# Gated cross-attention and routed experts on one core: routing of the first eight tiles moved into the attention loop, extra matmuls in TensorE's gaps, clears and constants moved to ScalarE

## The chip, the cores and the metric

The kernel runs on 1 core of one Trainium2 chip. The time is device microseconds of one execution, from which a median over several executions is taken. The profile is one execution taken by the hardware profiler; its times count from the first instruction of its span. Engines are named as in the profile: PE (TensorE matmul), PEld (its weight load), DVE (VectorE), ACT (ScalarE), POOL (GpSimd), SP (SyncE, which here only issues DMAs).

## The reference, cut to what matters

32 sequences of 64 tokens with 128 channels. A windowed cross-attention with 16 heads of 8 channels is added to x through a tanh gate; then each token is normalised, a router picks 2 of 8 experts for it, and the experts' outputs, weighed by a softmax over the two logits, are added through a second gate.

```python
x = x + tanh(g_xattn[0]) * xattn(layernorm(x), ctx, ctx, wq, bq, wk, bk, wv, bv, wo, bo)
def ffn(x, Wr, br, Wg, Wu, Wd):                    # E = 8 experts, K = 2, D = 128, H = 512
    topk_logits, topk_idx = top_k(x @ Wr + br, 2)
    gates = sum(one_hot(topk_idx, 8) * softmax(topk_logits)[..., None], -2)
    for e in range(8):
        out += gates[..., e:e+1] * ((silu(x @ Wg[e]) * (x @ Wu[e])) @ Wd[e])
x = x + tanh(g_ffn[0]) * ffn(layernorm(x), Wr, br, Wg, Wu, Wd)
```

## The kernel before, in words

The 2048 tokens are 16 tiles of 128 tokens (NT = 16), in four quarters of four tiles. The order on each engine is written out by hand in the block of that engine, and semaphores tie the engines together; no scheduler moves anything.

**Start.** SP loads tokens and context by quarters. DVE normalises quarter 0 (`norm_stats`, `norm_scale`, `norm_apply`: 4 instructions of L966, which write XN), writes a constant column into VB (L977), and then does the statistics of the other three quarters, with one scale for all (L943, L949, L951 to L959). POOL clears the four staging buffers in QE (one of 128 x 2048 at L428, three at L464) between the masks it builds, and issues the first two experts' weight loads only after that. PE transposes and projects each quarter to keys, queries and values; ACT and DVE evict them as a high and a low half in 16 bits. SP writes those out to `parts` and reads them back in another layout (`load_stack`, L365) into QE and KS.

**Attention.** For each tile t, `lead(t + 2)` and then `follow(t)` are issued on each engine. On PE, `lead` computes scores, of which DVE takes row maxima (`MX`, L1080, two instructions); `follow(t)` turns the output of tile t - 3 (`turn_output`), computes the transposed scores, turns the maxima of the next tile (`max_rows`), multiplies probabilities and values of tile t - 1 (`products`) and projects tile t - 3 (`project`, LAG = 3). ACT takes the exponentials (L621, two a tile). DVE divides (`normalise`, L1091 and L1092) and forms X2 = x + gate * attention (`after_attention`, L1016, L1019). On the side ACT and POOL split expert weights into two 16-bit halves (`high_halves`, `low_halves`).

**Routing.** The first eight tiles are batch 0, the last eight batch 1. A batch is normalised again (`norm_scale`, `norm_apply` into XN2), turned on PE (`turn_normed`), evicted by ACT (`normed_out`), multiplied with the router's weights (`route`, 4 matmuls a quarter); DVE picks the two experts (`choose`, 14 small instructions), PE counts how many tokens come before (`count`), DVE makes the row numbers (`places`). `expert_rows` (L1034 to L1036) makes the rows that are sent. POOL writes the expert number pattern into them (`iota`, L480, one a quarter, at the odd tiles 9, 11, 13 and 15) and then sends 32 scatters of 128 rows each to `routed` (L502), 16 a batch: batch 0 waits for `places(0)`, batch 1 for `places(1)`. In batch 0, `choose(0)` stands on DVE in tile 15 ahead of `normalise(14)`, and on PE `count(0)` stands behind the last `project`; `places(0)` follows the loop.

**Experts.** When all 32 scatters have landed, SP reads 39 tiles of 128 rows (L399) and PE, DVE and ACT run them in a pipeline (`ffn_step`); POOL scatters each tile's result (L514). At the end the results are read back, weighed and added, and written out.

## Time and profile before

| | |
|---|---|
| median of 3 runs | 326.42 us (316.84, 326.42, 327.44) |
| the profiled execution | 318.42 us, span 316.6 us |
| busy: PE, DVE, ACT, POOL | 212.8, 191.9, 155.4, 134.9 us |
| mean granted TensorE clock | 0.778 |

The page also has the span in 40 slices of 7.9 us (busy tenths; PEclk is the granted clock in tenths):

```profile
PE   0267859999994985545300048999999999999300
DVE  2998658344779516559650006777777777777246
ACT  1144616546882571011100006888888888888231
POOL 7960005554785242017777700333434343434311
PEclk9997975556996576555555559999999999999855
```

A column is a moment. Start and projections take the first 5 columns, attention columns 6 to 18, and around column 21 only POOL works: these are the scatters. From column 24 on the experts run, and the last two are the way out. Idle time of an engine is read together with what released it; the rows below have that in brackets.

### The profile page before, as it was taken

The numbers are of one execution on the slowest core, as the hardware profiler recorded it, in microseconds if no ns is written. First come the engines' busy times: TensorE is split into PE (matmuls) and PEld (weight loads), VectorE is DVE, ScalarE is ACT, GpSimd is POOL, SyncE is SP. The second block draws the span as 40 slices with busy tenths as digits, with TensorE's granted clock in tenths as the row PEclk, the third lists the DMA queues.
The fourth block names the chain that finished last, engine by engine and source line by source line (L and its number), as shares of the span: only waits on it lengthen the run. The fifth ranks groups of instructions, "written<-read, shape, count | busy, mean of one in ns | idle before, by whom it ended". The sixth has DMA issues, their size and how long they took to land.

```text
span 316.6 us, 6813 instructions
## 1 busy us (share of the span) xinstructions
PE 212.8 (67%) x2359; PEld 152.7 (48%) x2359; DVE 191.9 (61%) x506; ACT 155.4 (49%) x313; POOL 134.9 (43%) x163
## 2 busy tenths in 40 slices
PE   0267859999994985545300048999999999999300
PEld 0134537777882775424200014666666666666200
DVE  2998658344779516559650006777777777777246
ACT  1144616546882571011100006888888888888231
POOL 7960005554785242017777700333434343434311
PEclk9997975556996576555555559999999999999855
DMA  5654854968243000001132112111211111100084
GB/s 136 171 150 166 232 104 149 257 189 186 91 150 127 2 2 0 2 0 50 51 97 80 50 47 63 43 51 37 58 52 40 54 46 46 37 21 27 1 281 116
DMA packets 39152, 27.43 MB, mean 87 GB/s; under 512 B 16700, under 2 KB 36032, under 8 KB 39120
## 3 DMA queue, kind: packets, MB, share of 16 engines
q1 hardware_dynamic: 33792, 16.42, 19.5%
q0 software_dynamic: 4192, 10.51, 10.6%
q8 instruction: 20, 0.33, 0.4%
q10 hardware_dynamic: 1136, 0.08, 0.2%
q14 instruction: 12, 0.10, 0.1%
HBM read 17.07 MB, written 10.38 MB: 87 GB/s over the span
## 4 chain that ended last, share of the span: by engine, by line
PE 43%; DVE 22%; POOL 10%; ACT 10%; issue 7%; DMA 6%; SPq 1%; POOLq 0%; DVEq 0%; ACTq 0%
PE bank L682 35%; POOL routed L502 9%; DVE QE L1182 5%; ACT QE L645 4%; DVE QE L1172 4%; PE bank L898 4%; ACT QE L641 4%; PE bank L722 2%; DMA VB<-expert_out 2%; DMA X<-in_x_dram 2%; DVE C L1190 2%; DVE XN L966 1%; PE bank L764 1%; DVE MX L1080 1%; DVE stats L943 1%
## 5 line engine op out<-in xcount | busy, mean ns | idle before, releaser
L514 POOL DMA_INDIRECT expert_out<-QE,XG x39 | 40.7, 1042 | 76.7 <-DVE QE L1178 71.9
L682 PE MATMUL bank<-WE,XGT 128*128 x234 | 58.1, 385 | 0.9 <-DVE XGT L1163 0.9
L649 ACT ACTIVATE QE<-bank 128x512 f16<-128x512 f16 x78 | 45.9, 589 | 7.1 <-PE bank L898 7.0
L469 POOL TENSOR_TENSOR WE<-WS,WE 128x512 f16<-128x512 f32 x16 | 19.5, 1221 | 57.9 <-ACT WE L599 57.8
L502 POOL DMA_INDIRECT routed<-QKX,pos x32 | 31.7, 990 | 28.4 <-DVE pos L1065 19.0
L641 ACT ACTIVATE QE<-bank 128x512 f32<-128x512 f32 x39 | 23.3, 598 | 40.8 <-PE bank L682 38.8
L682 PE MATMUL bank<-WE,QE 128*128 x312 | 32.1, 246 | 0.7 <-DVE QE L1178 0.7
L1182 DVE TENSOR_TENSOR QE<-QE 128x512 f16<-128x512 f32 x39 | 27.0, 692 | 8.9 <-ACT QE L645 7.7
L1172 DVE TENSOR_TENSOR QE<-QE,bank 128x512 f32<-128x512 f32 x39 | 26.8, 688 | 8.7 <-ACT QE L641 8.6
L682 PEld LDWEIGHTS bank<-WE,XGT 128*128 128x128 f16 x234 | 21.5, 99 | 20.7 <-issue 2.4
L868 PE MATMUL bank<-ident,XG 128*128 128x128 f16 x78 | 10.8, 221 | 29.8 <-DMA XG<-routed 29.8
L682 PE MATMUL bank<-VB,P 128*64 128x18 f32 x512 | 24.9, 247 | 8.7 <-DVE C L1016 8.7
L1163 DVE COPY XGT<-bank 128x256 f16<-128x256 f16 x39 | 11.4, 291 | 30.2 <-PE bank L868 30.2
L682 PEld LDWEIGHTS bank<-VB,P 128*64 128x64 f32 x512 | 23.3, 186 | 11.6 <-issue 10.9
L898 PE MATMUL bank<-ident,QE 128*128 128x128 f16 x312 | 24.2, 220 | 5.0 <-DVE QE L1182 2.7
L868 PEld LDWEIGHTS bank<-ident,XG 128*128 128x128 f16 x78 | 7.6, 99 | 39.2 <-DMA XG<-routed 29.9
L621 ACT ACTIVATE P<-bank 128x512 f32<-128x512 f32 x32 | 19.0, 598 | 15.3 <-PE bank L682 14.9
L645 ACT ACTIVATE QE<-QE 128x512 f16<-128x512 f32 x39 | 24.5, 627 | 3.5 <-DVE QE L1172 3.5
L587 ACT ACTIVATE xT<-bank 64x128 f32<-64x128 f32 x32 | 8.7, 271 | 33.8 <-PE bank L722 33.6
L682 PEld LDWEIGHTS bank<-WE,QE 128*128 128x128 f16 x312 | 23.9, 98 | 2.3 <-issue 1.0
L1080 DVE TENSOR_REDUCE MX<-bank 128x8 f32<-128x512 f32 x32 | 20.5, 683 | 5.3 <-PE bank L682 5.3
L898 PEld LDWEIGHTS bank<-ident,QE 128*128 128x128 f16 x312 | 17.5, 98 | 9.7 <-DVE QE L1182 9.0
(159 smaller groups left out, 365.2 us busy)
## 6 DMA issues: line engine op xcount, KB each, us to landing
parts<-QKX SPq DMA_DIRECT2D x28, 128.0 KB, 3.4
XG<-routed SPq DMA_DIRECT2D x39, 64.5 KB, 1.8
WS<-in_L_ffn_Wg_dram POOLq DMA_DIRECT2D x8, 256.0 KB, 3.1
WS<-in_L_ffn_Wu_dram POOLq DMA_DIRECT2D x8, 256.0 KB, 3.5
WS<-in_L_ffn_Wd_dram POOLq DMA_DIRECT2D x8, 256.0 KB, 5.0
KS<-parts SPq DMA_DIRECT2D x4, 512.0 KB
VB<-expert_out SPq DMA_DIRECT2D x4, 512.0 KB, 5.5
QE<-parts SPq DMA_DIRECT2D x16, 96.0 KB
```

The costliest lines, as they stand in the source:

```text
L469: pool.tensor_tensor(gate_or_up(e, k, 1), WS[:, e % 2, k, :], gate_or_up(e, k, 0), ALU.subtract)
L502: pool.indirect_dma_start(out=routed[:, :], out_offset=bass.IndirectOffsetOnAxis(ap=pos[:, k, t:t + 1], axis=0), in_=XHL[q][:, k, j, :], i ...
L514: pool.indirect_dma_start(out=expert_out[:, :], out_offset=bass.IndirectOffsetOnAxis(ap=XG[:, u, 2 * D:XW].bitcast(I32), axis=0), in_=YS[: ...
L621: act.activation(P32[:, t % 2, 512 * rp:512 * rp + 512], bank[2 + rp][:, :], ACT.Exp).then_inc(s_exp[rp], 1)
L641: act.activation(SG[:, s % 2, :], bank[s % 2][:, :], ACT.Silu).then_inc(s_silu, 1)
L645: act.activation(HH[:, s % 2, 0, :], HF[:, s % 2, :], ACT.Copy).then_inc(s_hh, 1)
L649: return act.activation(HT[:, p, k, :], bank[4 + p][:, :].bitcast(F16)[:, H * k:H * k + H], ACT.Copy)
L682: return pe.matmul(o, a, b, start=start, stop=stop, skip_group_check=True)
L898: tr = pe.transpose(bank[4 + p][:, :].bitcast(F16)[:, at:at + P], HH[:, p, k, P * hc:P * hc + P], ident16[:, :])
L1080: last = dve.tensor_reduce(MX[:, t % 2, 4 * rp:4 * rp + 4, :].rearrange("p v b -> p (v b)"), bank[rp][:, :].rearrange("p (n k) -> p n k", ...
L1172: dve.tensor_tensor(HF[:, p, :], SG[:, p, :], bank[2 + p][:, :], ALU.mult).then_inc(s_h, 1)
L1182: dve.tensor_tensor(HH[:, p, 1, :], HF[:, p, :], HH[:, p, 0, :], ALU.subtract).then_inc(s_hl, 1)
```

## The change

1. **Clears and constants.** The clears of staging buffers 1 to 3 go from POOL to ACT (two after the first eviction of context, one after that of WO), and the constant columns of VB from DVE to ACT.
2. **Router of batch 0, earlier.** The aggregation of statistics is done tile by tile in `after_attention`. The scale of batch 0 stands in tile 11 (`norm_batch`), ahead of `normalise`; quarter 0 is normalised by ACT, quarter 1 by DVE in tile 12. PE turns both in tile 12 and multiplies with the router's weights in tile 13; DVE makes the rows of quarter 0 in tile 13, chooses in tile 14, and makes the rows of quarter 1 and the places in tile 15; PE counts in tile 15. POOL's four `iota` stand at tiles 8 to 11. The last three outputs are turned, projected and added with no routing between them.
3. **Batch 1.** ACT normalises quarter 3 beside DVE's quarter 2; DVE evicts quarter 3's turned tile.
4. **Extra matmuls** (`keep_warm`): 128 x 128 by 512, of a constant with itself, into a bank that nothing reads: 8 behind the scores of tile 0, 4 behind those of tile 1, 16 ahead of batch 1's turning, 20 ahead of the experts.

```diff
@@ SP
-                sp.wait_ge(s_zeros, q + 1)
+                if q == 0:
+                    sp.wait_ge(s_zeros, 1)
+                else:
+                    sp.wait_ge(s_cleared, q)
@@ POOL
-            for q in range(1, NQ):
-                pool.memset(stacks[q], 0.0).then_inc(s_zeros, 1)
-                if t >= NT // 2 and t % 2:
-                    q = (t - NT // 2) // 2
+                if NT // 2 <= t < NT // 2 + NQ:
+                    q = t - NT // 2
@@ ACT
+            for b in (0, 1):
+                act.activation(VB[:, :, :, 9 * b + 8], half_b[:, b:b + 1].unsqueeze(2).to_broadcast([P, NT, HEADS]), ACT.Copy)
+            def clear(q):
+                act.activation(stacks[q].rearrange("p (a n) -> p a n", n=P),
+                               ones_f[:, :].unsqueeze(1).to_broadcast([P, 16, P]), ACT.Copy, scale=0.0).then_inc(s_cleared, 1)
...
+            def norm_apply(q, n):
+                act.wait_ge(s_norm, n + 1)
+                for t in range(4 * q, 4 * q + 4):
+                    last = act.activation(XN2[:, t, :], X2[:, t, :], ACT.Identity, scale=nt[:, t:t + 1], bias=nb[:, t:t + 1])
+                last.then_inc(s_xn2[q], 1)
...
@@ PE
+            def keep_warm(at, n):
+                for _ in range(n):
+                    mm(at[:, :], ones_b[:, :], ones_b[:, :].unsqueeze(1).to_broadcast([P, 4, P]), True, True)
+                if t == 0:
+                    pe.wait_ge(s_lo, 3 * (NQ - 1))
+                    keep_warm(bank[4], 8)
                 if t == 1:
-                    pe.wait_ge(s_lo, 3 * (NQ - 1))
                     max_rows(0)
+                    keep_warm(bank[4], 4)
...
+                if t == NT - 4:
+                    turn_normed(0)
+                if t == NT - 3:
+                    route(0, 0)
+                    route(0, 1)
+                if t == NT - 1:
+                    count(0)
                 if t > 0:
                     products(t - 1)
                 if t >= LAG:
                     project(t - LAG)
-                if t == NT - 3:
-                    turn_normed(0)
-                if t == NT - 2:
+                if t == NT - 4:
                     turn_normed(1)
-                if t == NT - 1:
-                    route(0, 0)
-                    route(0, 1)
...
-            count(0)
+            pe.wait_ge(s_x2, NT - 1)
+            keep_warm(bank[5], 16)
...
+            pe.wait_ge(s_sent, 16 * (K * NT - LAST))
+            keep_warm(bank[5], 20)
@@ DVE
-            for b in (0, 1):
-                last = dve.tensor_copy(VB[:, :, :, 9 * b + 8], half_b[:, b:b + 1].unsqueeze(2).to_broadcast([P, NT, HEADS]))
+            def norm_batch(n):
+                ts = tiles(BATCHES[n])
+                dve.wait_ge(s_mv, ts.stop)
+                norm_scale(ts)
+                dve.scalar_tensor_tensor(out=nb[:, ts], in0=mv[:, ts, 0], scalar=-1.0, in1=nt[:, ts],
+                                         op0=ALU.mult, op1=ALU.mult).then_inc(s_norm, 1)
...
+                if t == NT - 5:
+                    norm_batch(0)
+                if t == NT - 4:
+                    norm_apply(XN2[:, 4:8, :], X2, 1, s_xn2[1])
+                if t == NT - 3:
+                    dve.wait_ge(s_ids, NQ)
+                    expert_rows(0)
+                if t == NT - 2:
+                    choose(0)
                 if t == NT - 1:
-                    choose(0)
+                    expert_rows(1)
+                    places(0)
...
+            norm_batch(1)
+            norm_apply(XN2[:, 8:12, :], X2, 2, s_xn2[2])
             expert_rows(2)
+            dve.wait_ge(s_x2t, NQ)
+            dve.tensor_copy(XN2T[:, 1, :], xt_bank[3][:, :]).then_inc(s_x2ev[3], 1)
             expert_rows(3)
             choose(1)
```

Two places in the order of the instructions show what the prediction speaks of. The first is DVE at the end of the attention loop, before, from `normalise(14)` to the places of batch 0 (RS and O are `normalise`, C and stats `after_attention`, pos the row numbers that POOL's scatters wait for):

```order
L1091 RECIPROCAL RS<-bank 128x16
L1092 TENSOR_TENSOR O<-bank,RS 128x8x2x8
L1016 SCALAR_TENSOR_TENSOR C<-bank,tg,X 128x128
L1019 BN_STATS stats<-C 128x6
L1057 TENSOR_TENSOR rank<-bank,ebase 128x64
L1060 TENSOR_TENSOR le<-oh,rank 128x64
L1061 TENSOR_REDUCE posf<-le 128x8
L1060 TENSOR_TENSOR le<-oh,rank 128x64
L1061 TENSOR_REDUCE posf<-le 128x8
L1065 CAST pos<-posf 128x2x8
L1016 SCALAR_TENSOR_TENSOR C<-bank,tg,X 128x128
```

Now, the same engine from the rows of quarter 1 (QKX) in tile 15:

```order
L1088 CAST QKX<-X 128x4x128
L1089 TENSOR_TENSOR QKX<-X,QKX 128x4x128
L1090 COPY QKX<-QKX 128x4x256
L1111 TENSOR_TENSOR rank<-bank,ebase 128x64
L1114 TENSOR_TENSOR le<-oh,rank 128x64
L1115 TENSOR_REDUCE posf<-le 128x8
L1114 TENSOR_TENSOR le<-oh,rank 128x64
L1115 TENSOR_REDUCE posf<-le 128x8
L1119 CAST pos<-posf 128x2x8
L1145 RECIPROCAL RS<-bank 128x16
L1146 TENSOR_TENSOR O<-bank,RS 128x8x2x8
L1060 SCALAR_TENSOR_TENSOR C<-bank,tg,X 128x128
```

The row numbers of batch 0 now stand ahead of `normalise(14)`, with two divisions and four updates of X2 behind them instead of two updates.

The second place is PE behind the last tile's scores, now (P is the probabilities, WO the projection, ones_b the constant of the extra matmuls):

```order
L710 MATMUL bank<-ohb,ones_b 128x8
L710 MATMUL bank<-VB,P 64x18 x16
L710 MATMUL bank<-WO,xT 128x128
L755 MATMUL bank<-ident,O 64x128 x2
L710 MATMUL bank<-VB,P 64x18 x16
L710 MATMUL bank<-WO,xT 128x128
L755 MATMUL bank<-ident,O 64x128 x2
L710 MATMUL bank<-WO,xT 128x128
L755 MATMUL bank<-ident,O 64x128 x2
L710 MATMUL bank<-WO,xT 128x128
L710 MATMUL bank<-ones_b 128x512 x16
L771 MATMUL bank<-ident,X 128x128 x8
```

The count (ohb) is ahead of the last two `products`; before, it stood where the 16 extra matmuls are now.

## Rows read from the trace of the kernel before

**Rows 1.** Windows of the span: start:end, length, busy (count) by engine, PEclk, DMA share, GB/s

```profile
49.77:77.04 27.27, 27.27 (x390) 21.14 (x389) 14.53 (x28) 13.58 (x34) 16.31 (x21) 0.50 0.73 188
77.04:93.88 16.84, 16.84 (x396) 13.57 (x395) 11.20 (x37) 14.13 (x36) 11.74 (x17) 1.00 0.39 112
141.00:181.00 40.00, 6.43 (x41) 5.82 (x41) 18.11 (x81) 2.69 (x4) 30.73 (x31) 0.50 0.20 63
```

**Rows 2.** The chain that ended last, its shares by line

```profile
by line: PE bank L682 35.0%; POOL routed L502 9.4%; issue 7.2%; DVE QE L1182 4.7%; ACT QE L645 4.3%; DVE QE L1172 4.2%; PE bank L898 4.1%; ACT QE L641 3.6%; PE bank L722 1.9%; DMA VB<-expert_out 1.9%; DMA X<-in_x_dram 1.6%; DVE C L1190 1.6%
```

**Rows 3.** Timeline, start: from, length, engine, line, tiles, count, idle before and releaser

```profile
9.41 0.60 ACT L560 ACTIVATE cT<-bank 128x512 f32<-128x512 f32 x1 [0.57 <-PE bank L694]
11.63 5.58 POOL L464 MEMSET QE<- 128x2048 f32 x3
12.03 3.44 DVE L966 TENSOR_SCALAR XN<-X,mv,nt 128x128 f32<-128x128 f32 x4
15.38 2.32 DVE L977 COPY VB<-half_b 128x256 f32<-128x256 f32 x2
24.11 1.12 DVE L966 TENSOR_SCALAR XN<-X,mv,nt 128x128 f32<-128x128 f32 x4
```

**Rows 4.** Timeline, attention from its second tile

```profile
40.36 1.29 DVE L1080 TENSOR_REDUCE MX<-bank 128x8 f32<-128x512 f32 x2
41.70 0.39 PE L682 MATMUL bank<-mask_q,query_id 64*128 64x512 bf16 x2 [2.58 <-DVE MX L1080]
43.72 0.61 PE L682 MATMUL bank<-mask_q,query_id 64*128 64x512 bf16 x2 [1.18 <-DVE MX L1080]
50.65 2.66 DVE L1102 TENSOR_TENSOR X<-X,bias_row 128x2048 f32<-128x2048 f32 x1
56.43 0.61 PE L682 MATMUL bank<-mask_q,query_id 64*128 64x512 bf16 x2
73.90 0.60 PE L682 MATMUL bank<-mask_q,query_id 64*128 64x512 bf16 x2
92.01 0.39 PE L682 MATMUL bank<-mask_q,query_id 64*128 64x512 bf16 x2
```

**Rows 5.** Timeline, tiles 11 to 14

```profile
93.88 0.60 ACT L621 ACTIVATE P<-bank 128x512 f32<-128x512 f32 x1 [0.32 <-PE bank L682]
100.15 0.61 PE L682 MATMUL bank<-mask_q,query_id 64*128 64x512 bf16 x2 [4.72 <-DVE MX L1080]
119.07 0.43 DVE L1034 CAST QKX<-X 128x512 f16<-128x512 f32 x1 [6.49 <-POOL QKX L480]
120.26 1.26 DVE L1036 COPY QKX<-QKX 128x1024 f16<-128x1024 f16 x1
```

**Rows 6.** Timeline, routing, its first and last instructions

```profile
128.36 0.23 DVE L1043 TENSOR_TENSOR lg<-bank,br_b 128x64 f32<-128x64 f32 x1 [4.25 <-PE bank L682]
131.59 0.16 DVE L1050 TENSOR_TENSOR m<-m 128x8 f32<-128x8 f32 x1
139.31 0.22 DVE L1057 TENSOR_TENSOR rank<-bank,ebase 128x64 f32<-128x64 f32 x1 [3.31 <-PE bank L682]
141.05 1.04 POOL L502 DMA_INDIRECT routed<-QKX,pos  x1 [19.01 <-DVE pos L1065]
157.97 0.15 DVE L1065 CAST pos<-posf 128x16 int32<-128x16 f32 x1
```

**Rows 7.** The scatters' line, and the longest of them

```profile
L502 POOL DMA_INDIRECT routed<-QKX,pos x32: 967/971/1220, 141.1 to 181.2; - x32
148.95 1.22 POOL L502 DMA_INDIRECT routed<-QKX,pos  x1 [0.30 <-issue]
```

**Rows 8.** Timeline, the experts' first two tiles on PE

```profile
186.21 0.39 PE L868 MATMUL bank<-ident,XG 128*128 128x128 f16 x2 [29.84 <-DMA XG<-routed]
187.06 2.71 PE L682 MATMUL bank<-WE,XGT 128*128 x6 [0.47 <-DVE XGT L1163]
190.35 1.47 PE L682 MATMUL bank<-WE,XGT 128*128 x6 [0.47 <-DVE XGT L1163]
```

More of the change, by code:

```diff
@@ L187, in flamingo_gated_block @@
         XGT = sb("XGT", [P, 2, 2, P], F16)
+        stacks = [QE[:, q].rearrange("p g s r t -> p (g s r t)").bitcast(F32) for q in range(NQ)]
         QEall = QE[:, :].rearrange("p v g s r t -> p (v g s r t)")
@@ L253, in flamingo_gated_block @@
         s_stats = sem("s_stats")
-        s_xn2 = sem("s_xn2")
+        s_mv = sem("s_mv")
+        s_norm = sem("s_norm")
+        s_xn2 = [sem(f"s_xn2_{i}") for i in range(NQ)]
         s_x2t = sem("s_x2t")
-        s_x2ev = sem("s_x2ev")
+        s_x2ev = [sem(f"s_x2ev{i}") for i in range(NQ)]
         s_lg = sem("s_lg")
@@ L426, in _ @@
             diagonal(ident)
-            stacks = [QE[:, q].rearrange("p g s r t -> p (g s r t)").bitcast(F32) for q in range(NQ)]
             pool.memset(stacks[0], 0.0).then_inc(s_zeros, 1)
@@ L560, in _ @@
                 act.activation(cT[:, par, :], bank[1][:, :], ACT.Copy).then_inc(s_trev, 1)
+                if t == 0:
+                    clear(1)
+                    clear(2)
                 act.wait_ge(s_tr, 2 * t + 2)
@@ L578, in _ @@
                     act.activation(WO[:, :], bank[3][:, 0:P], ACT.Copy).then_inc(s_wev, 1)
+                    clear(3)
             act.dma_start(br_b[:, :], br.partition_broadcast(P)).then_inc(s_wr, 16)
@@ L592, in normed_out @@
                 act.wait_ge(s_x2t, q + 1)
-                act.activation(XN2T[:, q % 2, :], xt_bank[q][:, :], ACT.Copy).then_inc(s_x2ev, 1)
+                act.activation(XN2T[:, q % 2, :], xt_bank[q][:, :], ACT.Copy).then_inc(s_x2ev[q], 1)
+            def norm_apply(q, n):
[3 more added lines that the diff above has]
+                last.then_inc(s_xn2[q], 1)
             def high_halves(e, k):
@@ L630, in _ @@
                 output_out(t)
+            norm_apply(3, 1)
+            normed_out(2)
             act.wait_ge(s_gin, 1)
             act.activation(m2[:, tiles(BATCHES[0])], m2[:, tiles(BATCHES[0])], ACT.Exp).then_inc(s_gexp, 1)
-            for q in BATCHES[1]:
-                normed_out(q)
             act.wait_ge(s_gin, 2)
@@ L972, in _ @@
             norm_stats(X, 0)
+            norm_means(tiles((0,)))
             norm_scale(tiles((0,)))
             norm_apply(XN[:, 0, :, :], X, 0, s_xn)
-            dve.wait_ge(s_halves, 1)
-            for b in (0, 1):
-                last = dve.tensor_copy(VB[:, :, :, 9 * b + 8], half_b[:, b:b + 1].unsqueeze(2).to_broadcast([P, NT, HEADS]))
-            last.then_inc(s_vones, 1)
             dve.wait_ge(s_bqk, 16 * 2)
@@ L987, in _ @@
                 norm_stats(X, q)
+            norm_means(tiles((1, 2, 3)))
             norm_scale(tiles((1, 2, 3)))
@@ L1109, in follow @@
                     after_attention(t - LAG)
-                if t == NT - 6:
-                    dve.wait_ge(s_stats, tiles(BATCHES[0]).stop)
-                    norm_scale(tiles(BATCHES[0]))
-                if t == NT - 5:
-                    norm_apply(XN2[:, 0:4, :], X2, 0, s_xn2)
-                if t == NT - 4:
-                    norm_apply(XN2[:, 4:8, :], X2, 1, s_xn2)
-                if t in (NT - 3, NT - 2):
-                    q = t - (NT - 3)
-                    dve.wait_ge(s_xn2, q + 1)
-                    dve.wait_ge(s_ids, NQ)
-                    expert_rows(q)
             attention(lead, follow)
             normalise(NT - 1)
-            after_attention(NT - LAG)
-            places(0)
-            for t in range(NT - LAG + 1, NT):
+            for t in range(NT - LAG, NT):
                 after_attention(t)
-            dve.wait_ge(s_stats, NT)
-            norm_scale(tiles(BATCHES[1]))
-            for q in BATCHES[1]:
-                norm_apply(XN2[:, 4 * q:4 * q + 4, :], X2, q, s_xn2)
-            dve.wait_ge(s_xn2, NQ)
+            norm_batch(1)
+            norm_apply(XN2[:, 8:12, :], X2, 2, s_xn2[2])
             expert_rows(2)
+            dve.wait_ge(s_x2t, NQ)
+            dve.tensor_copy(XN2T[:, 1, :], xt_bank[3][:, :]).then_inc(s_x2ev[3], 1)
             expert_rows(3)
```

35 lines of the change are left out of this document (26 added, 9 removed).

## The prediction

> **What bounds the kernel now.** I read the page's slices first, then the windows, then the chain, then the timeline at the places where the chain changes engine. The chain's shares [rows 2] name two things outside the experts: PE's matmuls (35%, attention and experts together) and the 32 scatters on POOL (9.4%). The windows say why attention is long [rows 1]: from 49.77 to 77.04 the granted clock is 0.50 (the level of 1.2 GHz) and PE is busy 27.27 of 27.27 us; from 77.04 to 93.88 it is 1.00 (2.4 GHz). In the first window a tile takes 5.82 us (56.43 to 73.90 are three tiles [rows 4]), in the second 16.84 / 5 = 3.37. So at half clock PE sets the pace, and at full clock a tile costs 2.45 less. The clock fell at about 43.5, after PE had stood for 2.58 and 1.18 us waiting for DVE's maxima [rows 4].
>
> Then come stalls of another kind. After DVE's long scale of batch 0, PE waits 4.72 us; at 119.07 DVE has waited 6.49 for POOL's `iota`, which stands behind other work on POOL [rows 5]. The first scatter starts at 141.05, having waited 19.01 for the row numbers [rows 6]. From there POOL sets the end: 31 steps of 1.27 (0.97 and a gap of 0.30, 141.1 to 181.2 [rows 7]), and in the window from 141 to 181 PE is busy 6.43 of 40 us [rows 1]. Batch 1's row numbers were there at 157.97 [rows 6], 23 us before the last scatter. Anything that starts the first scatter earlier is worth its full length until batch 1 is the late one.
>
> **The sum**, against the profiled execution (318.4 us, span 316.6; its other 1.8 us stay). The median shown, 326.4, is 8 above it. An execution whose tiles 7 to 11 also run at half clock would be 5 x 2.45 = 12 longer less what a slower PE absorbs of the stall behind them, about 328: I take the two long runs for that.
>
> *Start.* The normalised quarter 0 took 3.44 us while POOL cleared buffers for 5.58; the same four instructions take 1.12 when POOL is silent [rows 3]. With the clears gone: -2.3. The VB columns, 2.32 on DVE [rows 3], leave its queue, and all behind it (statistics, scale, quarter 1) moves up: -2.3. ACT takes the columns while it waits for the first turned weights; two clears lie in its wait for quarter 0's turned tile. A clear is four times a 128 x 512 eviction of 0.60 [rows 3], so 2.4 at most. The third delays the eviction of quarter 1's context, of which I let 0.4 show. Together -4.2; ends -2.3 and -4.6.
>
> *Extra matmuls.* Six 512-column matmuls take 1.47 at full clock and 2.71 at half [rows 8], so 0.25 and 0.45 each. The first 8 cost 2.0 in a gap of 2.58, the next 4 cost 1.0 in a gap of 1.18 [rows 4]: hidden at full clock, and at half clock 3.6 and 1.8, so 1.6 too long together. I expect that the clock does not fall at 43.5, since PE then works through the gaps, and that the loop keeps it: between 77 and 94 it did, with the same instructions [rows 1]. From 43.72 to 56.43 [rows 4] are 12.7 us; at full clock DVE's queue is left: three pairs of maxima (3 x 1.29), the bias (2.66), and an estimated 3.3 for seven short instructions (0.24 each, 14 of them from 128.36 to 131.75 [rows 6]) and the handovers, 9.8: -2.9. Then eight tiles from 56.43 to 92.01 [rows 4], 35.6 us, become 8 x 3.37 = 26.9: -8.7. Tile 12's stack is then needed some 15 us earlier than now, while SP's queue moves up by 4: +1.0, ends 0 and 3. (The Trainium skill, TensorE: Matmul & The Clock Gate, What's actually happening, says that activity releases the throttle. By that alone a busy loop would recover by itself; the trace disagrees, 27 us of a busy PE at 0.50.)
>
> *Tile 11 to the first scatter.* Before, 93.88 to 141.05 [rows 5, 6], 47.2 us. Now DVE is the longest queue from tile 11 on: three pairs of maxima 3.8; four times `normalise` and `after_attention`, each 11.20 / 5 - 1.27 = 1.0 [rows 1] and 0.4 for the added aggregation and handovers, 5.6; the scale, 14 small instructions at 0.2, 2.8; quarter 1's normalising 1.1; rows of two quarters 2 x 1.6; `choose` 3.4 (128.36 to 131.75) and `places` 1.5 (139.31 to 141.05 less an update) [rows 6]; and 1.5 waiting for `products(12)`. That is 22.9, beginning 0.7 before tile 11's exponential: 22.2. DVE's copies stretch beside POOL's arithmetic (1.26 at 120.26 where its like took 0.43 [rows 5]): +1.9, ends 0 and 4. So 24.1: -23.1. In it is the wait for `iota`, gone since all four are done by tile 11.
>
> *First scatter to last.* 32 scatters in a row again, if batch 1 is ready after 16 x 1.27 = 20.4. Before it took 17.1 (141.05 to 158.1). Now one more `normalise` and `products(15)` lie between (+1.2), two more updates (+1.7), an eviction on DVE (+0.65), and ACT takes one normalising (-1.1) and the loop the aggregation (-0.2): 19.4. The 16 extra matmuls, 4.0 at full clock, lie beside DVE's last update, scale and normalising (4.7); at half clock they take 7.2 and show 2.5. What is late next is thus batch 1, by little: +1.5 taken, ends 0 and 7.
>
> *Experts.* Twenty matmuls are 5.0 to 9.0 us against the four last scatters, their landing and the first read: from 179 to 186.2, 7 us. They hide unless the clock never rises. The first tile then runs at full clock: 2.71 becomes 1.47 [rows 8], with the turning -1.3; ends +1.8 and -1.5.
>
> Sum: -4.2 - 2.9 - 8.7 + 1.0 - 23.1 + 1.5 - 1.3 = -37.7: **281 us** (own range 275 to 289).
>
> **The rivals.**
>
> *Clock lost at tiles 12 to 15.* There a tile takes DVE 4.7 us, so PE works 3.37 of 4.7, and it fell before in sparser work. Its four tiles and the tail at half clock cost 8 more: 289.
>
> *Clock held only in part*, as in the profiled run: 281 + 2.9 + 8.7 and part of the last: about 299.
>
> *Extra matmuls do not hold the clock at all*, the change not doing what it is for: start -4.2; tiles 7 to 11 lose their full clock, +12.3; tile 11 to the first scatter 23.3 for four tiles and 5.5 for choosing, counting, rows and places, 28.8 for 47.2, -18.4; batch 1 comes 26 us after batch 0 instead of 20.4, +5.6; the twenty +1.8: 315.5. For it speaks that PE was wholly busy for 27 us without the clock rising.
>
> *Slower than before:* scatters beside DVE's work are held. The first 16 ran beside DVE's routing already, the longest 1.22 where the median is 0.97 [rows 7]; at +0.25 on all 32 it would be 8, 289. It turns slower only if a scatter costs 1.4 more (326.4 - 281 over 32), 2.7 a step; at 3.0 a step the time is 336. The Trainium skill (SBUF — State Buffer, SBUF: two separate sides) says that GpSimd cannot write descriptors while VectorE runs an instruction in a two-port mode, whole instructions long. Held by it once per copy or normalising, a scatter would wait 0.3 to 0.4; the trace shows no more than 0.25.
>
> **How the numbers follow.** 281 has 0.52; the loss at tiles 12 to 15 0.18; clock in part 0.12; not at all 0.15; slower 0.03. The range 272 to 306 holds the first three, 0.82, and the lower end takes a start and a contention at their good bounds. This kernel's runs differ by some 3%, so 2% is about what can be told from no change: faster than 319.9. All but the last two cases are there, and the fourth mostly (it is 3.4% below the median, but level with the shortest run shown): faster 0.92, same 0.05, slower 0.03.
>
> **What would show it.** Granted clock 1.00 from 40 to 80; XN's four instructions in 1.1; no idle time of DVE ending in `iota`; the first scatter at about 102, its 32 in a row with a gap of 0 to 4 at the 17th, the last at 142 to 147; experts from there as before. The forecast is wrong if the clock is at 0.50 in those windows, if scores wait for a stack at tile 12, or if the steps of the scatters exceed 1.3.

## The result and the profile after

The changed kernel takes 298.8 us in the median (297.0 to 306.3, 4 executions), the kernel before in the same comparison 321.6: ratio 0.943 [0.934, 0.952]. Measured again on another occasion it was 296.6 (295.5 to 301.5), ratio 0.931 [0.928, 0.934]. So it is faster by 6 to 7%, where 281 us, 12 to 14%, was forecast. Executions of one and the same program differ by up to 4% here (6% in one experiment), together with the granted clock; the ratios leave out those over 1.5% above the fastest.

The profiled execution took 298.70 us (span 297.0), clock 0.822 in the mean. Its slices, PE and PEclk, 7.4 us each:

```profile
PE   0479876999998699894004689999999999998200
PEclk9999995555799675559555999999999999999855
```

The columns of attention are 6 to 16. The clock is at half in columns 7 to 10 and falls again from 14 on. Windows of the same execution (start:end, length, busy and count by engine, PEclk, DMA share, GB/s) give the same with numbers, as [rows 1] did for the kernel before:

```profile
40.00:44.00 4.00, 3.10 (x76) 2.19 (x75) 3.21 (x6) 3.87 (x9) 1.62 (x2) 1.00 0.82 140
43.53:44.20 0.67, 0.00 (x0) 0.00 (x0) 0.67 (x1) 0.67 (x2) 0.67 (x2) 1.00 0.64 190
44.20:47.19 2.99, 0.00 (x0) 0.00 (x1) 2.08 (x3) 0.46 (x2) 2.99 (x2) 0.50 0.72 259
44.00:48.00 4.00, 0.81 (x18) 0.54 (x18) 2.27 (x3) 0.66 (x2) 3.99 (x3) 0.53 0.68 242
49.88:78.27 28.39, 28.39 (x394) 21.99 (x393) 12.50 (x32) 14.11 (x36) 12.82 (x17) 0.50 0.73 196
81.72:91.80 10.08, 10.08 (x238) 8.14 (x237) 7.37 (x22) 8.47 (x21) 8.48 (x16) 1.00 0.33 101
```

From 49.88 to 78.27 PE is busy all the time, at half clock, just as between 49.77 and 77.04 before. The half clock begins earlier, at 44.2, and the timeline of PE (from, length, line, tiles, count, idle before and releaser) says with what:

```profile
33.68 0.39 PE L710 MATMUL bank<-mask_q,query_id 64*128 64x512 bf16 x2 [0.97 <-DMA KS<-parts]
34.24 1.90 PE L710 MATMUL bank<-ones_b 128*128 128x512 bf16 x8
...
36.74 1.03 PE L710 MATMUL bank<-ones_b 128*128 128x512 bf16 x4
...
47.19 0.61 PE L710 MATMUL bank<-mask_q,query_id 64*128 64x512 bf16 x2 [3.66 <-DMA KS<-parts]
...
99.38 0.37 PE L799 MATMUL bank<-ident,MX 128*16 128x128 f32 x1 [4.32 <-ACT xT L607]
...
128.03 6.06 PE L710 MATMUL bank<-ones_b 128*128 128x512 bf16 x16
```

The first scores come at 33.68, and the first twelve extra matmuls run at full clock, about 0.25 us each. Then PE stands for 3.66 us, from 43.53 on, until the KS part of quarter 1's stack has landed (the stack is what `load_stack` reads back for a quarter, into QE and KS), ahead of the scores of tile 4, and for 4.32 us in tile 12. The clock falls inside both waits: 0.7 us into the first, at 44.2, and 3.7 us into the second, at 98.8. In the kernel before the first scores, the load of the same KS and the scores of tile 4 were these:

```profile
38.51 0.39 PE L682 MATMUL bank<-mask_q,query_id 64*128 64x512 bf16 x2
...
44.53 0.58 SPq L372 DMA_DIRECT2D KS<-parts  x1
...
51.79 0.61 PE L682 MATMUL bank<-mask_q,query_id 64*128 64x512 bf16 x2
```

There the scores of tile 4 come at 51.79 and wait for nothing. What held PE in tile 12 of the changed kernel is in the same stretch on DVE, POOL and ACT:

```profile
92.11 0.82 DVE L997 TENSOR_SCALAR ve<-mv 128x8 f32<-128x8 f32 x1
...
94.28 1.18 POOL L476 TENSOR_TENSOR WE<-WS,WE 128x512 f16<-128x512 f32 x1 [0.66 <-ACT WE L625]
94.47 1.01 DVE L1003 TENSOR_TENSOR y<-r 128x8 f32<-128x8 f32 x1
...
97.15 1.65 ACT L618 ACTIVATE X<-C,nb,nt 128x128 f32<-128x128 f32 x4 [3.01 <-DVE nb L1071]
```

DVE's scale takes from 92.11 to 97.11, 5.0 us for 14 small instructions. ACT's normalising of quarter 0 waits 3.01 us for it, and behind that, in ACT's queue, stands the eviction of output 9, which PE's `max_rows(13)` needs. The scatters:

```profile
L509 POOL DMA_INDIRECT routed<-QKX,pos x32: 963/967/1138, 121.8 to 163.0; - x32
...
143.72 0.97 POOL L509 DMA_INDIRECT routed<-QKX,pos  x1 [1.73 <-DVE pos L1119]
```

They run from 121.8 to 163.0 where they ran from 141.1 to 181.2 [rows 7], with the one gap at the 17th that the forecast spoke of.

### The profile page after: what moved, and what is told of

It reads as the page before. It is cut to its first block, busy times and chain, and to the rows that moved or that the text cites. A ratio compares the mean times of both kernels' runs of the same rounds, so it can differ in the third digit from the quotient of the medians.

```text
span 297.0 us, 6911 instructions
## 1 busy us (share of the span) xinstructions
PE 220.7 (74%) x2407; PEld 153.8 (52%) x2407; DVE 187.6 (63%) x499; ACT 164.2 (55%) x325; POOL 129.8 (44%) x160
## 4 chain that ended last, share of the span: by engine, by line
PE 46%; DVE 19%; ACT 12%; DMA 9%; POOL 5%; issue 5%; SPq 2%; POOLq 0%; DVEq 0%
PE bank L710 37%; DVE QE L1231 5%; POOL routed L509 5%; DVE QE L1221 4%; ACT QE L673 4%; PE bank L939 4%; ACT QE L669 4%; DMA KS<-parts 2%; DMA VB<-expert_out 2%; PE bank L755 2%; DMA X<-in_x_dram 2%; DVE C L1239 2%; DMA parts<-QKX 2%; PE bank L799 1%; SPq L380 1%
## 5 line engine op out<-in xcount | busy, mean ns | idle before, releaser
L710 PE MATMUL bank<-WE,XGT 128*128 x234 | 56.9, 379 | 0.9 <-DVE XGT L1212 0.9
L476 POOL TENSOR_TENSOR WE<-WS,WE 128x512 f16<-128x512 f32 x16 | 18.5, 1157 | 61.6 <-ACT WE L625 61.4
L710 PE MATMUL bank<-ones_b 128*128 128x512 bf16 x48 | 15.2, 483 | 18.5 <-DMA routed<-QKX,pos 18.5
L710 PE MATMUL bank<-VB,P 128*64 128x18 f32 x512 | 25.5, 250 | 0.8 <-DVE C L1060 0.8
L1227 DVE TENSOR_REDUCE QE<-bank 128x128 f32<-128x256 f32 x39 | 16.6, 425 | 6.7 <-PE bank L710 6.7
```

Source lines behind the costliest of these rows:

```text
L476: pool.tensor_tensor(gate_or_up(e, k, 1), WS[:, e % 2, k, :], gate_or_up(e, k, 0), ALU.subtract)
L710: return pe.matmul(o, a, b, start=start, stop=stop, skip_group_check=True)
```

## The experiments

The stages of every profiled execution are compared by three marks: tile 11's exponential (the last tile ahead of the routing work), the first scatter and the last. "Own" is that execution's own time, and "to the end" is what is left of it behind the start of the last scatter. A filler is a group of extra matmuls put ahead of a place where PE waits.

| kernel | median (range) | tile 11 | to first scatter | first to last scatter | to the end | own |
|---|---|---|---|---|---|---|
| before | 321.6 (315.7 to 327.4) | 93.88 | 47.2 | 40.2 | 137.2 | 318.4 |
| forecast | 281 | 79.1 | 24.1 | 41.6 | 135.9 | 280.7 |
| changed | 298.8 (297.0 to 306.3) | 91.80 | 30.0 | 41.2 | 135.7 | 298.7 |
| changed, again | 296.6 (295.5 to 301.5) | 96.00 | 28.9 | 40.9 | 135.7 | 301.5 |
| e1 filler at stack 1 | 288.1 (285.7 to 294.4) | 79.15 | 31.6 | 40.9 | 135.7 | 287.4 |
| e2 and at tile 12 | 287.2 (283.2 to 289.6) | 84.96 | 26.0 | 41.1 | 136.5 | 288.6 |
| e3 no extra matmuls | 302.9 (294.9 to 305.6) | 95.83 | 30.2 | 42.6 | 137.1 | 305.6 |
| e4 without the 16 | 298.1 (289.8 to 301.3) | 91.19 | 30.1 | 42.6 | 135.6 | 299.3 |
| e5 normalising later | 286.7 (285.0 to 290.0) | 85.72 | 27.9 | 40.9 | 135.6 | 290.0 |
| e6 KS first | 301.3 (288.9 to 306.6) | 99.93 | 29.9 | 40.9 | 135.8 | 306.6 |
| e7 before, fillers alone | 308.5 (307.4 to 311.3) | 83.94 | 46.3 | 40.2 | 137.0 | 307.4 |
| e8 the 14 alone | 291.1 (285.9 to 293.7) | 81.02 | 28.3 | 40.9 | 135.7 | 285.9 |
| e9 four fillers | 285.0 (283.7 to 285.9) | 81.49 | 27.1 | 41.3 | 135.7 | 285.5 |
| e10 KS first, four fillers | 287.6 (286.3 to 294.5) | 83.62 | 26.2 | 40.8 | 135.8 | 286.4 |
| e11 and normalising later | 285.7 (281.9 to 292.4) | 80.29 | 24.5 | 41.4 | 135.7 | 281.9 |
| e13 as e11, QE first | 283.1 (282.5 to 285.3) | 83.75 | 24.8 | 40.9 | 135.8 | 285.3 |
| e14 and at weight waits | 285.0 (284.1 to 286.9) | 82.54 | 25.6 | 41.0 | 135.8 | 284.9 |
| e15 burst behind the fall | 295.8 (294.0 to 297.6) | 87.76 | 29.5 | 40.9 | 135.8 | 294.0 |

The two columns behind the first scatter hardly move. The miss is in the two ahead of them. Each stage is that of one execution only.

### Fillers in the two long waits (e1, e2)

```diff
@@ PE lead(t), e1 and e2
                 if t % 4 == 0:
+                    if t == 4:
+                        pe.wait_ge(s_max, t)
+                        keep_warm(bank[0], 14)
                     pe.wait_ge(s_stack[q], 80)
@@ PE follow(t), e2 alone
+                    if t == NT - 4:
+                        keep_warm(bank[7], 16)
                     if t >= LAG:
                         pe.wait_ge(s_otev, t - LAG + 1)
                     max_rows(t + 1)
```

> The changed kernel with 14 more extra matmuls on PE in tile 2, ahead of the wait for quarter 1's stack, where PE stood idle for 3.66 us. Theory 1 (that one idle stretch dropped the clock, and the half clock from 47 to 78 is the missing gain): granted clock 1.00 from 44 to about 93, scores of tile 4 still at about 47 because the stack lands then, tile 11's exponential at 47.2 + 2.7 + 9 x 3.37 = 80 instead of 91.8, so 298.8 - 12 = 287 us. Rival (the loop cannot hold the full clock whatever stands in that gap): clock 0.50 in 48 to 76 as in the changed kernel, 298 to 300 us. Third possibility: the clock holds but a later stack (quarter 2, lands about 60) becomes the wait; then 290 to 295.

Measured 288.1 us, ratio 0.901 [0.891, 0.910] to the kernel before. Two windows and two rows of its PE:

```profile
44.00:80.00 36.00, 34.90 (x782) 26.96 (x782) 25.56 (x66) 26.59 (x67) 28.92 (x39) 1.00 0.82 229
84.00:116.00 32.00, 27.89 (x309) 23.50 (x309) 20.29 (x68) 14.72 (x38) 12.65 (x16) 0.52 0.10 33
...
43.30 3.20 PE L710 MATMUL bank<-ones_b 128*128 128x512 bf16 x14
...
86.50 0.37 PE L799 MATMUL bank<-ident,MX 128*16 128x128 f32 x1 [3.80 <-ACT xT L607]
```

With fourteen matmuls that compute nothing, in a gap where PE waited anyway, the clock stays at 1.00 for these 36 us. Tile 11's exponential is at 79.15, within 0.1 of the forecast; that is the earliest of all versions with this filler, the others have it between 81 and 86. Theory 1 holds, with the size expected (287). The second fall, at the wait in tile 12, is still there.

> As the run before, and 16 more extra matmuls in tile 12 ahead of max_rows(13), where PE stood idle for 4.32 us behind ACT's norm_apply. Theory 2 (that stretch dropped the clock a second time): granted clock 1.00 from 44 to the end of the attention loop, tiles 12 to 15 about 3 us shorter in all, the 16 extra matmuls ahead of batch 1 in 4.0 instead of 6.6 us, so 4 us less than the run before: 283 us. Rival (the sparse work of tiles 13 to 15 drops the clock again by itself): the same as the run before within 1 us.

```profile
85.00:100.00 15.00, 14.20 (x231) 10.51 (x230) 12.06 (x36) 10.39 (x25) 7.53 (x11) 1.00 0.26 85
101.00:118.00 17.00, 14.28 (x169) 11.44 (x168) 12.29 (x45) 6.72 (x19) 9.25 (x11) 0.50 0.06 21
...
61.87 0.27 PE L799 MATMUL bank<-ident,MX 128*16 128x128 f32 x1 [1.44 <-ACT xT L607]
```

Tile 11 to the first scatter falls from 31.6 to 26.0, so theory 2 holds for tile 12. The clock then falls at about 101 with PE hardly idle, so it is only half right about tiles 13 to 15, and there the rival may be. The whole is 287.2 (0.897 [0.883, 0.911]), not 283, and not to be told from e1's 288.1: the profiled execution began its attention 2.5 us later and had the clock at half from 63.3 to 66.7, behind a wait of 1.44 us that ended at 61.9.

### What the extra matmuls of the change give (e3, e4)

```diff
@@ PE, e3
-                for _ in range(n):
+                for _ in range(0):
@@ PE, e4
             pe.wait_ge(s_x2, NT - 1)
-            keep_warm(bank[5], 16)
```

> The changed kernel without any of its 48 extra matmuls. My theory: since the clock is lost at 44 anyway, the first twelve give nothing, the sixteen cost 2.5 us at half clock on the path of batch 1, the twenty give 1.3: 297.5 us. Rival (they hold the clock where it counts): the full clock of tiles 8 to 11 goes too, 308 to 312 us.

> The changed kernel without the sixteen extra matmuls ahead of batch 1's turning (the wait for X2 stays). Theory: at half clock they take 6.64 us on the path to batch 1's row numbers and their cover is about 4.1, so the 17th scatter starts 2.5 us earlier: 296.3 us. Rival (they raise the clock for what follows, turning, router and count): no difference or 1 us slower.

Without any of the 48 the median is 302.9, 4 to 6 above the medians with them and between the 297.5 that I expected and the rival's 308. But the range, 294.9 to 305.6, overlaps theirs, and its shortest execution is shorter than theirs (297.0 and 295.5), so that neither the gain of the 48 nor my expectation is decided. The profiled execution, the longest of the four, had its full clock back for tiles 10 and 11 only, two tiles later than the changed kernel. Without the sixteen it is 298.1, from 289.8 to 301.3, no difference that can be told; this is what the rival said, and it does not prove its reason. The profiled executions show what the sixteen cost and give. In both kernels without them the 17th scatter waits longer, and the clock is at half beside batch 1's routing (e4):

```profile
144.55 0.97 POOL L509 DMA_INDIRECT routed<-QKX,pos  x1 [2.98 <-DVE pos L1118]
118.00:150.00 32.00, 14.03 (x115) 11.76 (x113) 23.11 (x90) 6.68 (x17) 21.77 (x23) 0.50 0.15 47
```

2.98 stands against 1.73 with the sixteen (2.99 in e3). So the sixteen, 6.06 us of them, seem to give back behind them what they take: the router's sixteen matmuls take 1.92 us at full clock, and took 3.55 at half in e4.

### The cause taken away instead of covered (e5, e6)

```diff
@@ ACT follow(t), e5 (on top of e1)
                 if t == NT - 4:
+                    norm_apply(0, 0)
                     normed_out(0)
                 high_halves(t // 2, t % 2)
-                if t == NT - 5:
-                    norm_apply(0, 0)
@@ PE follow(t), e5
+                if t == NT - 3:
+                    turn_normed(1)
                 pe.wait_ge(s_shift, t + 1)
...
-                if t == NT - 4:
-                    turn_normed(0)
...
                     project(t - LAG)
                 if t == NT - 4:
-                    turn_normed(1)
+                    turn_normed(0)
@@ SP load_stack(q), e6 (the changed kernel, this alone)
+                sp.dma_start(KS[:, q, :, :] ... .then_inc(s_stack[q], 16)
                 for r in range(4):
                     sp.dma_start(QE[32 * r:32 * r + 24, ...
-                sp.dma_start(KS[:, q, :, :] ...
```

> As the run with 14 extra matmuls ahead of quarter 1's stack, and ACT's normalising of quarter 0 moved from the end of tile 11 to behind tile 12's exponentials; PE turns quarter 0 behind project(9) and quarter 1 at the start of tile 13. No extra matmuls at tile 12: the cause of PE's 3.8 us there is taken away. Theory 2 (ACT's queue, held by the instruction that waits for DVE's scale, makes the second stall and drops the clock): tile 12's exponential at 83 instead of 86.4, granted clock near 1.00 to about 95, first scatter at 106 to 107 instead of 110.8, 284 us. Rival (the stall moves to the next instruction that needs DVE, since DVE's scale of 4.8 us holds the division of tile 11): first scatter at 110 or later, 287 to 289 us.

> The changed kernel with one difference: SP issues the load of KS ahead of the four of QE in every quarter. KS is the largest (512 KB) and took about 6 us from its issue at 41.2 to its landing at 47.15. If its own length decides, quarter 1's stack is complete at about 45 and PE stands for 1.5 to 2 us instead of 3.66; if that is short enough for the clock, 287 us, otherwise 297. Rival (the last of the five lands last whichever it is): stack at 47, 298.8 us.

e5 measured 286.7 (0.903 [0.897, 0.909]). Tile 12's exponential now follows tile 11's by 3.36 us, but PE's wait only moved, to `products(11)`, as the rival said. From tile 11 to the first scatter are 27.9, better than 31.6 and about what 106 to 107 less e1's 79.15 would be. The whole is not to be told from e1's 288.1 and lies at the rival's edge. Its execution also shows the next stack as a wait, and the clock behind it:

```profile
61.25 0.39 PE L709 MATMUL bank<-mask_q,query_id 64*128 64x512 bf16 x2 [1.37 <-DMA KS<-parts]
...
91.92 1.32 PE L709 MATMUL bank<-VB,P 128*64 128x18 f32 x32 [2.75 <-DVE C L1062]
...
62.00:75.00 13.00, 13.00 (x176) 10.12 (x178) 6.54 (x16) 6.17 (x16) 6.50 (x10) 0.50 0.82 208
```

In e6 PE no longer waits for the stack: its wait ahead of tile 4 is 1.37 us and ends with DVE's maxima. That did not keep the clock. The profiled execution fell to half clock at 49.9, inside this wait, and stayed there until 138.7, with PE busy almost all the time:

```profile
50.18 0.61 PE L710 MATMUL bank<-mask_q,query_id 64*128 64x512 bf16 x2 [1.37 <-DVE MX L1134]
...
50.00:136.00 86.00, 83.73 (x1066) 66.66 (x1067) 46.01 (x142) 40.51 (x102) 42.01 (x56) 0.50 0.34 94
```

Its four executions are at 288.9, 296.4, 306.1 and 306.6 with mean clocks of 0.851, 0.826, 0.778 and 0.778. The time follows the clock. Why one execution keeps it and another does not, no run shows.

### The extra matmuls on their own (e7, e8)

```diff
@@ PE lead(t), e7: the kernel before, and keep_warm
+                    if t == 4:
+                        pe.wait_ge(s_max, t)
+                        keep_warm(bank[0], 14)
                     pe.wait_ge(s_stack[q], 80)
...
+                if t == 0:
+                    pe.wait_ge(s_lo, 3 * (NQ - 1))
+                    keep_warm(bank[4], 8)
                 if t == 1:
-                    pe.wait_ge(s_lo, 3 * (NQ - 1))
                     max_rows(0)
+                    keep_warm(bank[4], 4)
@@ PE lead(t), e8: e1 without its first twelve
                 if t == 0:
                     pe.wait_ge(s_lo, 3 * (NQ - 1))
-                    keep_warm(bank[4], 8)
                 if t == 1:
                     max_rows(0)
-                    keep_warm(bank[4], 4)
```

> The kernel before, with extra matmuls alone: 8 behind the scores of tile 0, 4 behind those of tile 1, 14 ahead of the wait for quarter 1's stack; nothing else of the change. Theory 1: the clock holds at 1.00 from 43.7 on through tiles 1 to 6, 2.9 + 8.7 = 11.6 us less, about 306.6 us against 318.2. Rival (a half clock there comes from something else than these gaps): 318 us.

> The changed kernel with the 14 extra matmuls ahead of quarter 1's stack, but without its 8 and 4 behind the scores of tiles 0 and 1. Theory: DVE's maxima leave gaps of 2.58 and 1.18 us again, the clock falls there at about 40 and the fourteen come too late and take 6.3 us at half clock, 1 to 2 us more than the wait: 299 to 302 us. Rival (only the long gap ahead of the stack counts): 288 us as with all of them.

```profile
44.00:84.00 40.00, 39.38 (x888) 30.06 (x882) 27.94 (x70) 29.85 (x74) 29.57 (x37) 1.00 0.80 211
86.00:130.00 44.00, 31.63 (x355) 26.27 (x355) 23.38 (x73) 14.20 (x37) 11.58 (x15) 0.51 0.06 19
```

e7, 308.5 us (0.976 [0.967, 0.986]), is the forecast's clock term by itself: 26 matmuls and no other edit move tile 11 from 93.88 to 83.94, 9.9 us for a forecast of 11.6, and all of it arrives at the end of the profiled execution. By the ratio and its interval it is 4.5 to 10.5 us. The routing part is untouched (46.3 us to the first scatter). e8, 291.1 us (0.921 [0.913, 0.929]), refutes my expectation of 299 to 302. In its profiled execution the clock did fall at 37 in DVE's gaps (2.26 and 1.17 us), but came back at 44:

```profile
38.00:43.00 5.00, 5.00 (x71) 3.58 (x67) 1.99 (x4) 1.91 (x5) 0.00 (x0) 0.50 0.69 116
...
45.07 3.19 PE L710 MATMUL bank<-ones_b 128*128 128x512 bf16 x14
```

The fourteen were already at full clock (0.23 us each). So the fourteen that the change lacks are worth 8 to 11 us. What its first twelve are worth beside them, runs of two occasions do not settle: the medians are 3 apart, 291.1 and 288.1, but the ranges are nearly the same (285.9 to 293.7 and 285.7 to 294.4).

### More fillers, and the better version (e9 to e14)

```diff
@@ PE lead(t), e9, e13 and e14
+                    if t in {4: 14, 8: 6, 12: 4}:
+                        pe.wait_ge(s_max, t)
+                        keep_warm(bank[0], {4: 14, 8: 6, 12: 4}[t])
                     pe.wait_ge(s_stack[q], 80)
@@ PE follow(t), e11, e13 and e14
+                if t == NT - 4:
+                    keep_warm(bank[7], 10)
                 if t > 0:
                     products(t - 1)
@@ PE follow(t), e14
+                    if t in (5, 9):
+                        keep_warm(bank[7], 5)
                     if t >= LAG:
                         pe.wait_ge(s_otev, t - LAG + 1)
```

e9 and e10 have e2's sixteen in tile 12, e10 and e11 have e6's order of loads and 5, 4 and 3 extra matmuls for the three stacks (the 5 ahead of the wait for the maxima), and e11, e13 and e14 have e5's order on ACT and PE.

> As the run with fillers at quarter 1's stack (14) and at tile 12 (16), and fillers of 6 and 4 extra matmuls ahead of the stacks of quarters 2 and 3. In earlier runs the clock fell after waits of PE of 1.37 us (stack of quarter 2) and 1.44 us (ACT behind a weight load), and not after waits of 0.64 and 0.33. Theory: with those two stacks covered the clock stays at 1.00 from 44 to about 100 in most executions; tile 11's exponential at 79 to 81, first scatter 106, 283 us, and a smaller spread than with two fillers (283.2 to 289.6). Rival: the added ten (2.5 us) only delay PE where it was not waiting, 287 to 289 us.

> KS loaded ahead of QE in each quarter, which brought tile 2's exponential from 49.9 to 47.7 although the attention loop began 2.6 us later, so tile 4's scores are not held by the stack. Fillers: 5 ahead of tile 4's maxima, 4 and 3 ahead of the stacks of quarters 2 and 3, 16 at tile 12. Theory: as the run before less 2 us, 281 us. Rival (the fillers ahead of tile 4 are too few or in the wrong place and the clock falls at 45 to 50 in some executions): a wide spread, 283 to 300 us.

> As the run before, but with ACT's normalising of quarter 0 behind tile 12's exponentials, quarter 0 turned behind project(9), quarter 1 at tile 13's start, and the filler of tile 12 (10 extra matmuls) ahead of products(11), where PE then waited 2.75 us for DVE's scale. Theory: tile 11's exponential to the first scatter in 24 to 25 us (24.1 was the forecast, 26.0 with fillers alone), 280 us. Rival (DVE's queue decides there whatever ACT and PE do): within 1 us of the run before.

> The changed kernel once more, unaltered, on the same chip as the three versions with fillers, so that they are compared with it on one chip: 297 to 306 us, ratio to the kernel before 0.943 as first measured, if the chip makes no difference.

e9: 285.0 us, 0.896 [0.892, 0.899], all four executions within 2.1 us of one another, where the kernels with open gaps spread over 4 to 18 us. Against e1, tile 11 comes later by about what the extra ten matmuls take (81.5, not 79.2), and the steadiness is what they seem to buy; four executions say so.

```profile
44.00:95.00 51.00, 49.35 (x969) 36.28 (x967) 37.15 (x100) 35.62 (x89) 35.25 (x47) 1.00 0.63 173
96.00:117.00 21.00, 18.91 (x207) 14.62 (x204) 14.57 (x55) 6.89 (x19) 11.86 (x13) 0.50 0.06 20
```

e10: 287.6 (0.903 [0.897, 0.909]). KS first was no gain: tile 4 comes earlier, but PE then outruns a weight load, waits 1.68 us behind ACT until 57.3, and the clock is at half until 64.2. A wait of 1.27 us for quarter 3's QE, until 78.4, is not followed by a fall before 98. The rival of a wide spread was right. e11, 285.7 (0.891 [0.883, 0.900]), has in its fastest execution, 281.9 us, every stage about as forecast: 80.3, 24.5, 41.4 and 135.7 against 79.1, 24.1, 41.6 and 135.9; its slowest took 292.4. The changed kernel again, ratio 0.931, answers whether the chip makes the difference: hardly. Its profiled execution adds a caution. There the stack came almost in time, and the clock fell all the same:

```profile
44.38 0.39 PE L710 MATMUL bank<-mask_q,query_id 64*128 64x512 bf16 x2 [0.76 <-DMA KS<-parts]
...
45.00:91.00 46.00, 46.00 (x634) 35.71 (x633) 22.29 (x57) 22.01 (x54) 24.96 (x33) 0.50 0.54 148
```

So it is not the 3.66 us as such, and the changed kernel's first trace says the same: there the clock fell 0.7 us into the wait. Here PE waited 0.20, 0.22 and 0.76 us between 40.5 and 44.4, and the clock fell at 44.9. In the four profiled executions with QE first, the change's first twelve matmuls and nothing in that gap (the changed kernel twice, e4, e15) the clock fell between 43.5 and 44.9. In none of the eight with 14 matmuls at that place did it fall between 44 and 56. That is what shows the filler to hold the clock, and not the shortening of a wait.

> QE ahead of KS as in the changed kernel, fillers of 14, 6 and 4 extra matmuls ahead of the stacks of quarters 1 to 3, ACT's normalising of quarter 0 behind tile 12's exponentials, and the filler of tile 12 (10) ahead of products(11). Theory: the fillers of the version with four of them (285.0 us, spread 2.1) and the order that brought tile 11 to the first scatter to 24.5 us together: tile 11's exponential at 81.5, first scatter at 106, 282.5 us with a spread of 3 us or less. Rival (the order gave nothing, that execution was only lucky with its clock): 285 us.

> As the run before, and 5 extra matmuls in tiles 5 and 9 ahead of max_rows, where PE waited up to 1.68 us for ACT behind a weight load (and the clock fell behind it in two profiled executions). Theory: these waits are what is late next at full clock; covering them costs nothing where they exist and 1.25 us each where not: 282 us, the slowest execution under 285. Rival (cost without a gain): 284 to 285 us.

```profile
44.00:97.00 53.00, 51.44 (x1050) 38.68 (x1047) 38.67 (x103) 38.66 (x95) 37.41 (x49) 1.00 0.57 166
```

e13 has the lowest median, 283.1 us (282.5 to 285.3); e9's range overlaps it. The kernel before was at 324.7 on that occasion, its two shortest executions at 316.8 and 319.3; against these two 283.1 is 0.89. Tile 11 to the first scatter takes 24.8, and 24.5 and 25.6 in e11 and e14, against 26.0 to 27.1 with fillers and the old order (e2, e9, e10), so the order of ACT and PE did give something. e14's fillers at the weight waits cost 2 us: its rival was right. In e13's profiled execution PE had no wait of 0.6 us or more between 44 and 97 that they could have covered.

### A burst behind the fall (e15)

```diff
@@ PE lead(t), the changed kernel
                 if t > 0:
                     pe.wait_ge(s_max, t)
+                if t == 6:
+                    keep_warm(bank[0], 16)
```

> The changed kernel with 16 extra matmuls inside tile 4's iteration, after the clock has fallen, and none ahead of quarter 1's stack. It asks whether a burst of 512-column matmuls brings the clock back where the loop's own matmuls (PE wholly busy) did not for 27 to 31 us. Bursts behind the loop were followed by 1.00 after 4 to 6 us. If so here: 1.00 from about 62 to 66 on, tile 11's exponential near 89, 296 us. If not: the burst costs 7.2 us at half clock, tile 11's exponential at 97 to 99, 304 us.

```profile
46.00:56.00 10.00, 9.85 (x153) 7.76 (x153) 3.20 (x7) 4.83 (x12) 5.35 (x7) 0.50 0.80 184
...
56.48 5.96 PE L710 MATMUL bank<-ones_b 128*128 128x512 bf16 x16
...
62.00:94.00 32.00, 29.01 (x679) 23.01 (x676) 23.85 (x69) 23.47 (x59) 22.04 (x32) 1.00 0.48 132
```

The burst began at half clock and ended at full clock, 4.8 us in, and the loop kept 1.00 from then to the wait in tile 12. 295.8 us, as the first case said. With the loop's own matmuls, PE just as busy, 31 us passed in the changed kernel, 48 in its second profile and over 80 in e6, but 14 in e5 and 3 in e2, so one burst alone proves little. The sixteen ahead of batch 1 say the same more often: in all thirteen profiled executions that have them the clock was back 2.4 to 5.0 us behind their start, and in e3 and e4, which lack them, it stayed at 0.50 through the routing.

## Why the prediction was wrong

**The step that failed** reads: "I expect that the clock does not fall at 43.5, since PE then works through the gaps, and that the loop keeps it." The clock did hold past 43.5, to 44.2. The loop did not keep it, because the loop was not unbroken: PE, now early and fast, ran into a wait of 3.66 us for quarter 1's stack, and the sum had looked for such a wait at tile 12 alone. In the kernel before, PE came to tile 4 at half clock, at 51.79, and its trace shows no wait there. Start to tile 11 was forecast to shrink by 14.8 us (4.2 + 2.9 + 8.7 - 1.0) and shrank by 2.1; with that one wait filled it shrinks by 14.7 in e1, and by 8 to 13 in the six other profiled versions of the changed kernel that have the fourteen. That e1 meets the forecast so closely is thus in part luck. Of the miss of 18.0 us these are 12.7. The reading behind the step was also off: before, the clock fell at 42.8, inside the wait of 1.18 us that [rows 4] show and not behind it.

**Tile 11 to the first scatter**, 24.1 forecast, 30.0 measured: another 5.9. Two things. The clock: my first rival, lost at tiles 12 to 15 at a price of 8, had the right place, but in the changed kernel it fell inside a wait of 4.32 us and not in sparse work. "It fell before in sparser work" was a misreading too: in the kernel before it fell at 97.4, inside the wait of 4.72 us of [rows 5]. For what comes behind that wait the rival is not refuted, since the clock falls there in every version with the wait filled. And the order: ACT's normalising, which the forecast booked as a relief for DVE, stands ahead of an eviction that PE needs. That an instruction moved to another engine blocks that engine's queue while it waits was not priced. With the clock held in tile 12 26.0 are left (e2), with the order changed as well 24.5, 24.8 and 25.6 (e11, e13, e14). The sum of DVE's work was thus right to 1.5 us.

**Contention** was in the sum with 1.9 us for all of it; in the scale alone it is 2.2 (5.0 for the 2.8 of 14 instructions). DVE's 94.47 + 1.01 ends 0.02 after POOL's 94.28 + 1.18; the same instruction takes 0.17 at 93.87, when POOL computes nothing. The 0.43 that the prediction set beside a copy's 1.26 is a cast of half the size; the same copy takes 0.43 in the changed kernel, at 107.41, so the price stands. The Trainium skill (SBUF — State Buffer, SBUF: two separate sides) says that a VectorE instruction with two SBUF inputs and a GpSimd instruction that reads SBUF block one another for a whole instruction; these rows agree. No run here took POOL's work away to test it.

**Right:** the start (-4.8 measured, -4.2 forecast; the normalising takes 1.12 at 12.01); `iota` no longer waited for; the scatters' step of 1.27 and the gap at the 17th (first to last 41.2, forecast 41.6), the longest scatter 1.14, so that the slower rival found nothing; the experts (-1.5, forecast -1.3). The four measured terms give back the total: -2.08 - 17.21 + 1.03 - 1.46 = -19.72, and 318.42 - 298.70 is 19.72.

**The rivals.** "Clock held only in part, about 299" is what came, in the number and in the place where the clock was lost, at 0.12; it did not name the wait for the stack. Its weight was too low for a reason that stood in the text: the trace already showed a busy PE that stayed at 0.50 for 27 us, so one overlooked gap had to cost all that lies behind it. A forecast in which eleven tiles each depend on no gap anywhere should have searched every wait that a faster PE would meet (stacks, weight loads, evictions), and should not have given such a chain 0.52. "No hold at all, 315.5" priced the rest of the change too low: without any extra matmul it is 302.9 (e3), with the full clock still there for two or three tiles of the profiled execution. The whole spread of 272 to 306 did hold the result.

The Trainium skill (TensorE: Matmul & The Clock Gate, HAM oscillation — how this bites in real kernels) describes a kernel whose PE waits for a DMA in each round and falls back to half clock in it. The trace agrees in that the clock fell in a wait for a DMA, that for KS, and PE then worked for 31 us at half clock.

**Open:** why anything from 3 to over 80 us of the loop's own matmuls passes before the clock returns, where it was back 2.4 to 5.8 us behind the start of every burst of 16 or 20 that began at half clock; why a wait is followed by a fall 0.4 us after it began in one execution (e4) and 3.7 in another place; and why the clock falls near tile 13 even in the versions with fillers (at 95 to 101 in e2, e9, e10, e11, e13 and e14, with PE busy 0.95 of the 15 us ahead of it in e2). No experiment here separated these.

## What to carry to other kernels

Speeding an engine up can move it into waits that the trace of the slow version does not show, and here such a wait cost PE its clock; so list for each resource when it is ready, not only who waited for it. Filling such a wait with work that is thrown away costs nearly nothing where the wait is there in any case; in e1 3.2 us of it were worth 8 to 11, while e14's at waits that were not there cost 2. Shortening the wait (e6) was not enough. Before an instruction that waits is moved to another engine, look at what stands behind it in that queue.

## What was unexpected of the hardware

The executions of one program differ by when the clock comes back: at 78 us in one profile of the changed kernel, at 92.6 in the other. In the loop, waits of PE with a fall in them or within 1.4 us behind them were as short as 1.04 (e11), 1.37 (e5, e6), 1.44 (e2), 1.45 (e8) and 1.68 us (e10), and once 0.76 behind two shorter ones; one of 1.27 (quarter 3's stack in e10) and one of 0.64 (the same in e1) were not followed by one. So the length of a wait alone does not tell whether the clock falls.

The attention loop itself begins 2.5 us later in some executions (tile 0's exponential at 42.2 to 42.5 in e2, e6 and e13, at 39.5 to 40.1 in the other versions of the changed kernel with its first twelve). The projections of quarter 1 show where, first in the changed kernel, then in e2:

```profile
21.50 1.13 PE L710 MATMUL bank<-cT,wkT 128*128 128x512 f32 x2
...
21.50:25.00 3.50, 3.50 (x20) 2.54 (x20) 3.50 (x8) 2.54 (x4) 0.00 (x0) 1.00 0.44 150
```

```profile
22.47 2.08 PE L710 MATMUL bank<-cT,wkT 128*128 128x512 f32 x2 [1.02 <-ACT cT L576]
...
22.40:25.90 3.50, 3.43 (x4) 1.51 (x5) 1.94 (x6) 1.19 (x3) 0.00 (x0) 0.52 0.45 150
```

The same two matmuls take 2.08 instead of 1.13: they wait 1.02 us for an eviction that stands behind ACT's third clear, the clock falls inside this wait and is at 0.50 until 25.8. It is the same loss as at the stack, only earlier. The clear was booked at 0.4. It makes PE wait for nothing in the changed kernel's first profile and for 0.38 in its second, without a fall, and for 0.93 to 1.18 in e13, e2 and e6, each time with half clock for 3.4 us or so behind it. No run here moved the clear.
